# Fused embedding, attention and feed-forward kernel: where the patch convolutions and the first exchange are placed

**Profiler page.** The page is one execution under the profiler, slowest core; times in us unless marked ns, Lnnn a source line. Parts: engine busy times, 40 slices in busy tenths (PEclk is TensorE's granted clock), DMA queues, the critical chain, the costliest instruction groups (busy, mean ns, idle before and its releaser), DMA issues.

```text
span 802.6 us, 17161 instructions
## 1 busy us (share of the span) xinstructions
PE 749.5 (93%) x6580; PEld 658.5 (82%) x6580; DVE 498.8 (62%) x1499; ACT 312.5 (39%) x713; POOL 122.8 (15%) x174
## 2 busy tenths in 40 slices
PE   3449999999999999999999999999999999999998
PEld 1337799869998799878998699987998789977987
DVE  6654855677375763868456773858647783657433
ACT  2603652164423563154522554134621545235320
POOL 2230220310211120311203111302203102101000
PEclk8657999999999999999999999999999999999999
DMA  7930022100400013000311005000220004000000
GB/s 229 251 98 19 2 87 62 37 25 5 148 16 25 25 54 95 23 20 25 105 44 40 22 5 148 20 20 25 73 76 25 2 25 130 19 5 25 1 1 23
DMA packets 36652, 41.76 MB, mean 52 GB/s; under 512 B 9207, under 2 KB 33687, under 8 KB 36381
## 3 DMA queue, kind: packets, MB, share of 16 engines
q1 hardware_dynamic: 35035, 37.52, 16.2%
q0 software_dynamic: 1536, 3.15, 1.4%
HBM read 12.79 MB, written 4.27 MB: 21 GB/s over the span
## 4 chain that ended last, share of the span: by engine, by line
PE 81%; DVE 10%; issue 2%; SPq 2%; POOL 2%; DMA 1%; ACT 1%; ACTq 0%; DVEq 0%; POOLq 0%
PE ps L912 43%; PE ps L1088 19%; PE ps L965 4%; PE ps L1002 3%; PE ps L973 2%; PE ps L1016 2%; PE ps L918 2%; SPq L297 2%; PE ps L924 1%; PE ps L1023 1%; DVE stats L615 1%; PE ps L956 1%; DVE h L697 1%; DVE ctx_n L691 1%; PE ps L1033 1%
## 5 line engine op out<-in xcount | busy, mean ns | idle before, releaser
L912 PE MATMUL ps<-x2t,w_hi 128*128 128x256 f32 (+3 forms) x1200 | 291.0, 310 | 0.0
L912 PE MATMUL ps<-x2t,w_lo 128*128 128x256 f32 (+3 forms) x800 | 232.1, 303 | 0.0
L912 PEld LDWEIGHTS ps<-x2t,w_hi 128*128 128x128 f32 (+1 forms) x1200 | 201.5, 184 | 4.3 <-issue 0.5
L1088 PE MATMUL ps<-w_down,hid 128*128 128x192 f32 (+1 forms) x960 | 186.8, 336 | 10.8 <-DVE h L764 5.8
L748 DVE TENSOR_TENSOR hid<-sg,ps 128x256 f32<-128x256 f32 (+1 forms) x192 | 90.9, 473 | 138.2 <-PE ps L912 116.7
L1088 PEld LDWEIGHTS ps<-w_down,hid 128*128 128x128 f32 (+1 forms) x960 | 153.6, 187 | 19.4 <-issue 7.3
L912 PEld LDWEIGHTS ps<-x2t,w_lo 128*128 128x128 f32 (+1 forms) x800 | 147.0, 184 | 2.4 <-issue 0.2
L505 ACT ACTIVATE sg<-ps 128x256 f32<-128x256 f32 (+1 forms) x192 | 81.5, 425 | 135.9 <-PE ps L912 133.9
L664 DVE TENSOR_REDUCE mx<-ps 128x4 f32<-128x612 f32 x96 | 73.9, 785 | 9.1 <-PE ps L965 8.8
L764 DVE SCALAR_TENSOR_TENSOR h<-ps,rt,h 128x192 f32<-128x192 f32 (+1 forms) x120 | 49.9, 416 | 47.5 <-PE ps L1088 46.1
L474 ACT ACTIVATE hid<-ps 128x459 f32<-128x459 f32 x96 | 53.2, 554 | 47.4 <-PE ps L1002 37.7
(11 more groups left out here) (116 smaller groups left out, 966.8 us busy)
## 6 DMA issues: line engine op xcount, KB each, us to landing
q_stack<-qk_parts SPq DMA_DIRECT2D x48, 160.0 KB, 3.0
k_stack<-qk_parts SPq DMA_DIRECT2D x48, 160.0 KB, 3.0
q_stack<-qk_parts SPq DMA_DIRECT2D x48, 80.0 KB, 2.2
k_stack<-qk_parts SPq DMA_DIRECT2D x48, 80.0 KB, 2.0
hid<-in_w_split SPq DMA_DIRECT2D x8, 458.0 KB, 8.7
out<-h SPq DMA_DIRECT2D x8, 384.0 KB
patches<-in_patches SPq DMA_DIRECT2D x8, 300.0 KB, 2.9
w_down<-in_w_down SPq DMA_DIRECT2D x1, 1152.0 KB, 15.3
```

What stands on the lines that cost most here:

```text
L912: ins = mm(out, l, r, start=(i == 0), stop=(i == 4))
L1088: ins = mm(ps[0:n_tok(t), bank, 0:D], hid[:, CH * e + c, tok_cols(t)], w_down[:, CH * e + c], start=(c == 0), stop=(c == CH - 1))
```

**Starting point.**

| what | value |
|---|---|
| time, median of 3 | 801.07 us |
| profiled execution: own time / span | 804.71 us / 802.6 us |
| granted TensorE clock, mean | 0.968 |
| PE busy | 749.5 us (93%) |
| DVE / ACT / POOL busy | 498.8 / 312.5 / 122.8 us |
| chain that ended last | PE 81%, DVE 10%, issue 2%, SPq 2% |
| L918 (convolution) in that chain | 2% |
| L912 (split matmuls) / L1088 (`down`) in that chain | 43% / 19% |
| L297 (issues of the exchange) in that chain | 2% |

**Reference program.**

```python
h = _L0_tok_ref(x, conv_w, conv_b, pos_table)            # patch convolution + bias + position row
h = jnp.concatenate([h, _L0_txt_ref(x_txt, weight)], axis=1)   # clip(round(w * 1024)) / 1024 rows
h = h + _L0_attn_ref(_layernorm(h), Wq, bq, Wk, bk, Wv, bv, alphas)
#   12 heads of 16; scores = q k^T / 4 + sum_k alphas[h, k] * T_k(position difference); softmax; times v
h = h + _L0_ffn_ref(_layernorm(h), shared_gate, shared_up, shared_down,
                    routed_gate, routed_up, routed_down, router_w, routing_bias)
#   a shared expert silu(x gw) * (x uw) @ dw, and the best 2 of 3 routed experts, weighted by sigmoid scores
```

**Modification.** The patches of groups 1 to 7 are loaded in the prologue, and their convolutions run after the first query and key projections, each into its own or a reused bank. ScalarE copies each result out; those of groups 2 to 7 are stored to a DRAM scratch and read back, one per group. The first exchange is issued from two queues, 15 DMAs by SyncE and 9 by ScalarE. Weight pieces 4 to 7 and `w_down` are loaded behind it, into places where the patches of groups 4 to 7 stood; their high parts are made by ScalarE between the group's value copies and its exponentials, their low parts by GpSimd instead of VectorE. The banks of gate and up, of one value projection and of the `down` units are others, with waits to match.

```diff
-        GU_BANKS = [(0, 1), (3, 4), (2, 5)]
-        V_BANK = [6, 4, 6, 3]
+        GU_BANKS = [(3, 4), (2, 5), (0, 1)]
+        CONV_BANK = [4, 5, 0, 1, 2, 3, 4, 5]
+        V_BANK = [6, 4, 6, 4]
@@ unit
-                bank = 2 if u < WITH_VALUES - 1 else 7 if u < WITH_VALUES + len(SLOT) else 5 if u == E * T - 2 else 2
+                bank = [2, 3, 2, 7, 7, 7, 7, 7, 0, 1][v]
@@ sync
+            def load_image(n):
+                img_tokens.wait(sp, n - 1)
+                sp.dma_start(img_in[0:IMGS], img_d[n]).then_inc(img_loaded.handle, 16)
+            def exchange_first():
+                for share, products in ((0, range(6)), (1, range(6)), (3, range(3))):
+                    exchange_share(sp, 0, share, products)
...
-            for i in range(4, 8):
-                sp.dma_start(w_stage[i], a["w_split"][i]).then_inc(w_loaded[i], 16)
-            load_tokens(1)
+            for n in range(1, G):
+                load_patches(n)
+            load_ids(1)
+            exchange_first()
+            load_late_weights()
             sp.dma_start(w_down[:], a["w_down"]).then_inc(down_loaded, 16)
-            exchange(0)
+            store_images()
@@ gpsimd, group 0, after add_v_bias
+                if g == 0:
+                    for i in range(4, 8):
+                        low_weights(i)
@@ scalar
             gather_img(0)
-            for i in range(4, 8):
-                high_weights(i)
+            for share, products in ((2, range(6)), (3, range(3, 6))):
+                exchange_share(act, 0, share, products)
...
                 keep_tokens(g)
+                if first:
+                    for n in range(1, G):
+                        keep_image(n)
                 img_values(g)
...
                 values(g, [2, 3])
                 if first:
-                    act.wait_ge(w_split, 8)
+                    for i in range(4, 8):
+                        high_weights(i)
+                    act.wait_ge(w_split, 4)
+                    act.wait_ge(img_stored, 32)
@@ vector
-            for i in range(1, 8):
+            qk_low.wait(dve, 0)
+            for i in range(1, 4):
                 low_weights(i)
@@ tensor
             def conv(n):
-                patches_in.wait(pe, n)
+                pe.wait_ge(patches_in[n], 16)
+                if n == 6:
+                    img_tokens.wait(pe, 0)
+                if n == 7:
+                    img_copied.wait(pe, 0)
...
             for i in range(2 * QKC):
                 qk(0, i)
+            for n in range(1, G):
+                conv(n)
             pe.wait_ge(tables_in, 16 * 4)
...
-                    if left and i == 2:
-                        v_txt_done.wait(pe, g, 2)
-                        conv(g + 1)
                     if i == 3:
                         v_img_done.wait(pe, g)
                     if not first:
                         down(g - 1, FIRST + i)
-                if left:
-                    img_tokens.wait(pe, g + 1)
...
                     if what == "unit" and not first:
-                        pv_copied.wait(pe, g, NB * QUADS - (i < E * T - 1))
                         down(g - 1, i)
@@ down
-                    comb_done.wait(pe, n, u if u > FIRST and u != WITH_VALUES - 1 and not tail else u - 1)
+                    comb_done.wait(pe, n, u if WITH_VALUES <= u < E * T - 2 and not tail else u - 1)
```

More of the change, by code:

```diff
@@ L90, in build @@
         token_ids = sb("token_ids", [P, NB], I32)
-        patches = sb("patches", [P, KCONV, IMGS])
+        patches = sb("patches", [P, KCONV * IMGS])
+        img_in = sb("img_in", [P, D])
         tok = sb("tok", [P, T, D])
@@ L139, in build @@
         q_tab_rest = h2[0:HEADS].rearrange("h t d -> h (t d)")[:, 0:NORD * S]
+        n_patch = KCONV * IMGS
+        patch_of = [patches[:], patches[:], xn2_flat[:, 0:n_patch], xn2_flat[:, n_patch:2 * n_patch]] + [
+            flat[:, 2 * WPIECE * i:2 * WPIECE * i + n_patch] for i in (4, 5, 6, 7)]
+        image_of = [None, img_in[0:IMGS]] + [h2[0:IMGS, i] for i in range(T)] + [xn2_flat[0:IMGS, 0:D]]
         w_loaded = [sem(f"w_loaded{i}") for i in range(8)]
-        w_high, w_split = sem("w_high"), sem("w_split")
+        w_high, w_split, w_split_late = sem("w_high"), sem("w_split"), sem("w_split_late")
         small_loaded, late_loaded, down_loaded = sem("small_loaded"), sem("late_loaded"), sem("down_loaded")
@@ L147, in build @@
         tab_stored, tables_in, k_tail_in, passed = sem("tab_stored"), sem("tables_in"), sem("k_tail_in"), sem("passed")
-        ids_in, patches_in, emb_in = count("ids_in", 16), count("patches_in", 16), count("emb_in", 16 * NB)
-        conv_done = count("conv_done", 1)
+        ids_in, emb_in = count("ids_in", 16), count("emb_in", 16 * NB)
+        patches_in = [sem(f"patches_in{n}") for n in range(G)]
+        conv_done, img_copied = count("conv_done", 1), count("img_copied", 1)
+        img_stored, img_loaded = sem("img_stored"), count("img_loaded", 16)
         quant, img_tokens = count("quant", 1), count("img_tokens", 1)
@@ L177, in build @@
         nm_d = nc.dram_tensor("neg_max_scratch", (2, NB, HEADS, S), BF16).ap()
+        img_d = nc.dram_tensor("img_scratch", (G, IMGS, D), F32).ap()
         qtab_d = nc.dram_tensor("qtab_scratch", (3, NORD, HEADS, NB, PAD), BF16).ap()
         QK_BANK = [7, 6]
-        GU_BANKS = [(0, 1), (3, 4), (2, 5)]
-        V_BANK = [6, 4, 6, 3]
+        GU_BANKS = [(3, 4), (2, 5), (0, 1)]
+        CONV_BANK = [4, 5, 0, 1, 2, 3, 4, 5]
+        V_BANK = [6, 4, 6, 4]
         CTX_BANK = [6, 6, 6, 6, 6]
@@ L265, in qk_rest_of, with exchange_share @@
             return qk_rest[:, i % 2]
+        SHARES = [(0, 0, P, q_stack, PROD_Q, 0), (1, 0, 64, q_stack, PROD_Q, 8),
+                  (1, 64, P, k_stack, PROD_K, 0), (2, 0, P, k_stack, PROD_K, 4)]
+        def exchange_share(eng, n, share, products):
+            t, r0, r1, stack, parts, h0 = SHARES[share]
+            qk_low.wait(eng, n, 2 * t + 2)
+            qk_mid.wait(eng, n, 2 * t + 2)
+            for i in products:
+                eng.dma_start(stack[i:BIAS0:len(parts), h0:h0 + (r1 - r0) // HD],
+                              qk_parts[r0:r1, t, parts[i]]).then_inc(stacks_in.handle, 16)
         def pass_waits(eng):
@@ L276, in _, with load_ids, load_patches, load_late_weights @@
         def _(sp):
-            def load_tokens(n):
+            def load_ids(n):
                 emb_in.wait(sp, n - 1)
                 pass_waits(sp)
-                conv_done.wait(sp, n - 1)
+                sp.dma_start(token_ids[:], a["ids"][n]).then_inc(ids_in.handle, 16)
+            def load_patches(n):
+                if n == 1:
+                    conv_done.wait(sp, 0)
+                if n == 2:
+                    sp.wait_ge(pos_ready, 1)
+                sp.dma_start(patch_of[n], a["patches"][n]).then_inc(patches_in[n], 16)
+            def load_late_weights():
+                for i in range(4, 8):
+                    conv_done.wait(sp, i)
+                    sp.dma_start(w_stage[i], a["w_split"][i]).then_inc(w_loaded[i], 16)
+            def store_images():
+                img_copied.wait(sp, G - 2)
+                sp.dma_start(img_d[2:G - 1].rearrange("n s d -> s n d"), h2[0:IMGS]).then_inc(img_stored, 16)
+                sp.dma_start(img_d[G - 1], image_of[G - 1]).then_inc(img_stored, 16)
+                sp.wait_ge(img_stored, 32)
+            def load_image(n):
+                img_tokens.wait(sp, n - 1)
                 pass_waits(sp)
[L282 to L287, removed]
+                sp.dma_start(img_in[0:IMGS], img_d[n]).then_inc(img_loaded.handle, 16)
             def exchange(n):
@@ L292, in exchange @@
                 pass_waits(sp)
[L293 to L298, removed]
+                for share in range(4):
+                    exchange_share(sp, n, share, range(6))
+            def exchange_first():
+                for share, products in ((0, range(6)), (1, range(6)), (3, range(3))):
+                    exchange_share(sp, 0, share, products)
             def load_neg_max(n):
@@ L326, in _ @@
             sp.dma_start(cheb, a["cheb"]).then_inc(tab_loaded, 16)
-            sp.dma_start(patches[:], a["patches"][0]).then_inc(patches_in.handle, 16)
+            load_patches(0)
             sp.dma_start(w_conv[:], a["w_conv"]).then_inc(small_loaded, 16)
@@ L358, in group @@
                 if left > 1:
-                    load_tokens(g + 2)
+                    load_ids(g + 2)
+                    load_image(g + 2)
                 if not first:
@@ L417, in _, with low_weights @@
             pool.wait_ge(late_loaded, 16 * 3)
+            def low_weights(i):
+                pool.wait_ge(w_high, i + 1)
+                c = slice(WPIECE * i, WPIECE * (i + 1))
+                nc.gpsimd.tensor_tensor(w_lo[:, :, c], w_stage[i], w_hi[:, :, c].bitcast(F32), ALU.subtract
+                                        ).then_inc(w_split_late, 1)
             def group(g, left=1):
@@ L456, in keep_tokens, with keep_image @@
```

(45 more changed lines are left out.)

**Effect.** The edit saved 2.9% of the run time.

The kernel after takes 777.78 us (median of four, 777.65 to 777.99), the kernel before in the same comparison 801.05 us. The ratio is 0.9706, with a 95% interval from 0.9688 to 0.9725: 23.3 us less.

What follows compares the result with a forecast made beforehand. The prediction took PE to bound the kernel from 92 us on and the first exchange before that; 11 + 5 + 6.5 = 22.5 us of gain gave 778.5 us, with 769 to 789 us as the range.

Steps and rivals of the forecast that it cites:

- main mechanism: Groups 1 to 6: their convolutions of about 2 us leave PE for its 17.17 us idle in the first exchange.
- three terms: Whole kernel: 11 us from convolutions, 5 us from down units in other banks, 6.5 us from the prologue; 22.5 us together.
- The convolutions: Groups 1 to 6: removing six convolutions gives at most 12 us; 11 us counted, maxima returning from DRAM shortly before needed.
- The units in other banks: Last two down units, seven groups: waits of 0.48 and 0.75 us go; up to 8.6 us, 5 counted for VectorE's chain.
- The prologue: Before the steady groups: 3 us from earlier scores, about 3 us from a higher clock, perhaps 0.5 us in group 0.
- The start: Prologue: exchange some 5 us sooner, convolutions 14 us or more; first scores near 47 us instead of 50.15, giving 3 us.
- The second part: Stretch from 50 to 72 us: granted clock was 0.54; PE coming from work, it should end about 3 us sooner.
- The third part: Group 0: convolution of 3.21 us goes, ScalarE's 3.52 us of weight copies precede its first exponentials; perhaps 0.5 us gain.
- The way to the other side: Prologue and groups: slow convolutions delay scores 8 us, waits cancel other gains; near 808 us; chance of slower 0.03.

**Why the prediction was right, and which of its parts were not.**

The kernel takes 777.8 us in place of 801.05 us, and 778.5 us was forecast. The direction and the main mechanism were right. That the sum came within 1 us is luck: two of its three terms were off by 4 to 6 us in opposite directions, and the tail, which it did not have, took 1.8 us back.

**The main cause.** From group 1 on PE has next to no slack, so what leaves it there comes off the time: between the transpositions of the maxima of groups 1 and 7, over 536 us, the waits of PE add up to 1.6 us in the kernel after. Six convolutions moved into a pause in the prologue. With the six computed once more in their old places the groups took 11.2 us longer, and the time rose from 777.8 to 788.8 us. The other half is the banks of the `down` units, with their waits. Put alone into the kernel before, they cut the groups by 8.9 us and the last group by 2.2 us. So 20.2 us come from the steady groups, and about 2 us from the last one.

**The convolutions: 11 us forecast, 11.2 us measured.** The forecast let 1 us of 12 go to the wait for the maxima from DRAM. In the kernel after this wait appears once in the groups, with 0.21 us in group 4. The 11.2 us hold only with the new banks in place. With the convolutions moved and the old banks kept, the groups took 549.4 us against 556.5 us before, so moving alone gave 7.1 us (1.2 us a group), and the banks then gave the other 13.1 us. The convolution had covered a wait of one unit on VectorE's combination of the one before it, in the same bank; with it gone, 0.51 us of waiting a group came to light. The forecast did not have this.

**The units in other banks: 5 us forecast, 10.8 us measured (8.9 us in six groups, 1.9 us in the last).** The mechanism was right: the last two units of a group waited 0.48 and 0.75 us for VectorE, and in banks of their own they wait no more. The forecast had 8.6 us as the bound of this and halved it, since VectorE's chain was thought to hold the next phase back. That halving is the step that failed. After the change PE goes in group 1 from the last context products through both units into the context turn and the gate steps with no wait at all in the record. And the bound counted only the two last units, while 0.2 us a group more went in the units beside the value projections. In the last group, which has no convolution, the kernel before waited 0.51 us there.

**The prologue: 6.5 us forecast, 2.5 us measured.** It has three parts: the start of the first scores, the pass of scores in query order, and the stretch from the maxima to the last context turn of group 0.

The start came 2.7 us sooner, and 3 us were forecast. With the exchange on one queue again the scores started at 50.06 us, as before (50.13 us), so this is the second queue. The size was right for another reason than the forecast gave. It had the exchange in 5 us sooner and the convolutions as what then sets the start; but PE finished the convolutions and still waited 0.70 us for the exchange, and the exchange came in only 2.7 us sooner. From one engine its 24 issues took about 0.6 us each, some 15 us in all. From two engines the last issue ended 6.2 us sooner, but then the DMA engines were busy all the time, where they had been busy for 0.55 of it, and the scores started 6.4 us after the last issue in place of 2.9 us. The Trainium skill, "DMA: Bandwidth & Descriptors", section "Issuing engines are not separate DMA queues", says that issuing from several engines saves only the time a sequencer needs to issue, which is usually small relative to the DMA itself. The trace agrees on what is saved, but here it was not small: an issue took 0.6 us, and one of the larger of these DMAs (160 KB) 3.0 us from issue to landing, the median over all groups.

The second part failed. A higher clock was to end the query-ordered pass about 3 us sooner; it took 12.39 us in a typical execution before and takes 11.74 us after, 0.65 us less. The first half of the pass is held by VectorE's maxima, of 0.80 and 0.63 us each, for which PE waits even at half clock. With the convolutions cut to a sixth, PE again came to it from a pause and at a clock of 0.64, and the pass took only 0.5 us longer. In the second half value projections stand between the scores and PE does not wait, and there the clock counts: in the two profiles with half clock to its end the pass took 13.7 us (the first of the kernel before) and 13.5 us (the new banks alone).

The third part went the other way: 0.5 us gain forecast, 0.8 us loss measured between the maxima and the last context turn of group 0 (25.92 before, 26.75 us after). Removing group 0's convolution gave nothing, since the maxima need 6.1 to 6.4 us from their transposition until PE can use them, in the six profiles in which PE waited for them in group 0 with nothing left to do, the typical one of the kernel before among them (1.49 us of waiting). With the convolution gone PE pauses 3.59 us there, and its next products run at half clock: 0.69 us for what takes 0.44 us later. The kernel before has such products too, but fewer, and its key-ordered pass took 19.8 us where that of the kernel after takes 20.5 us. With the convolution put back as filler the key-ordered pass took 19.2 us, which paid for its own later start and 0.4 us more. ScalarE's 3.52 us of weight copies, the cost that the forecast did see, end at 65.57 us, just after the maxima are in (65.38 us), and cost next to nothing in the kernel after. Behind the filler they ended at 68.35 us, with PE at full clock, and cost some 0.7 us.

**The way to the other side did not come about.** The forecast's rival, at 808 us, had the convolutions at half clock and waiting for their patches. The seven ended in 13.8 us (32.92 to 46.7 us), at a granted clock of 1.00 and without a wait for their patches, 0.7 us before the exchange was in.

**The execution that the forecast read.** Its profile of the kernel before came from an execution of 804.71 us, 3.6 us over the timed ones. The granted clock of 0.54 and the convolution of 3.21 us in group 0 were part of that; a second profile of the same kernel has 0.73 for the same stretch. Sizes of clock effects taken from it were too large.

**What to carry to other kernels.**

Where one engine has no slack in the steady part and a long pause in the prologue, work that depends on inputs only is worth moving into the pause at its full length, if the waits that it covered in its old place are removed with it: here 1.2 us a group without, 1.9 us with. A low granted clock in a stretch costs little where another engine sets its pace; look at what ends the waits there before counting the clock as a gain. A second issuing queue helps until the DMA engines are full; look at their busy share. Filler taken from in front of a DRAM round trip only lengthens the wait for it.

**What the runs showed of the hardware.**

Two things were not expected. The first is VectorE beside GpSimd. The timeline of DVE and POOL in the kernel after:

```profile
63.09 8.37 POOL L465 TENSOR_TENSOR w_lo<-hid,w_hi 128x916 fp32r<-128x916 f32 x4 [12.96 <-ACT w_hi L573]
65.09 2.31 DVE L668 TENSOR_SCALAR tok<-tok 128x768 f32<-128x768 f32 x1 [2.19 <-POOL w_lo L465]
```

The step of the embeddings' rounding takes 0.56 us in the kernel before and 2.31 us while GpSimd makes the low parts of the weights, at 2.09 us each on average. The Trainium skill, "SBUF — State Buffer", section "SBUF: two separate sides", calls the pair of ports that the two engines share an exclusive lock, held for a whole instruction. The trace agrees: 0.56 us and nearly one whole GpSimd instruction make 2.31 us.

In the traces this delay cost PE nothing. The key-ordered pass of group 0 took 19.24 us in the run with the added convolutions, where this work runs beside it, and 18.59 us in the kernel before with new banks, both with PE at 0.43 to 0.44 us for a step's scores. The 0.65 us between them are ScalarE's weight copies, as ACT and PE show, first of the run with the added convolutions and then of the new banks alone:

```profile
64.83 3.52 ACT L573 ACTIVATE w_hi<-hid 128x916 fp32r<-128x916 f32 x4
...
68.25 0.54 ACT L532 ACTIVATE hid<-ps 128x459 f32<-128x459 f32 x1
...
69.16 0.53 PE L1102 MATMUL ps<-hid,v_img 128*128 128x153 f32 x2 [1.06 <-ACT hid L538]
```

```profile
70.82 0.55 ACT L474 ACTIVATE hid<-ps 128x459 f32<-128x459 f32 x1 [3.89 <-PE ps L1004]
...
71.74 0.53 PE L1018 MATMUL ps<-hid,v_img 128*128 128x153 f32 x2 [0.40 <-ACT hid L480]
```

The first exponential began 1.13 us after the first scores (67.12 us) in the one and 0.46 us after them (70.36 us) in the other, and PE waited 1.06 us in place of 0.40 us for them.

The second is the tail. After a pause of 1.91 us for the router, the same 18 `down` units, with what follows them to the end of the program, took 21.4 us in four of the profiles and 23.1 to 23.2 us in the other four, whatever the kernel. In the first half of this stretch the granted clock is 1.00 in the one and 0.84 or 0.85 in the other. A difference of under 2 us between two kernels can come from there, and is better read from marks inside the trace.
